# A rounding multiply moved from VectorE to GpSimd, with a deeper weight ring and two reordered steps

**Profiler page.** How to read it: one execution, slowest core, us unless ns; L and a number is a source line. 1 busy time by engine, 2 the same in 40 slices (tenths; PEclk the granted TensorE clock), 3 DMA queues, 4 the chain that set the end, 5 groups by cost and what they waited for, 6 DMA issues and landing times.

```text
span 1712.8 us, 30242 instructions; the slowest of 8 cores (1695.7 to 1712.8 us)
## 1 busy us (share of the span) xinstructions
PE 1508.5 (88%) x7416; PEld 674.1 (39%) x7416; DVE 1330.9 (78%) x2593; ACT 921.2 (54%) x1396; POOL 423.0 (25%) x803
## 2 busy tenths in 40 slices
PE   5899989899988797669999999999999999999886
PEld 2444444344433343224434434334434334334332
DVE  1267666567766568999999999989989989989954
ACT  5255554456654339985555555545545546546533
POOL 0112221222221122332233323324314313311101
PEclk9899999999998777879999999999999999999998
DMA  9856666546655854450111101101101101101101
GB/s 293 277 182 214 217 215 197 182 162 208 206 173 177 262 183 131 159 173 1 42 34 50 50 25 50 50 26 50 50 25 50 50 26 50 51 1 50 50 25 50
DMA packets 54717, 191.30 MB, mean 112 GB/s; under 512 B 6800, under 2 KB 6800, under 8 KB 54032
## 3 DMA queue, kind: packets, MB, share of 16 engines
q1 hardware_dynamic: 45840, 160.00, 29.4%
q0 software_dynamic: 8704, 29.37, 4.9%
HBM read 143.20 MB, written 46.14 MB: 111 GB/s over the span
## 4 chain that ended last, share of the span: by engine, by line
DVE 35%; PE 28%; issue 21%; ACT 6%; DMA 5%; DVEq 3%; POOL 1%; SPq 1%; ACTq 0%; POOLq 0%
DVE F_y L1125 7%; PE bank L605 6%; PE bank L760 6%; DVE F_y L1135 6%; DVE F_u L1207 4%; PE bank L543 4%; PE bank L724 4%; PE bank L589 3%; DVE F_Mn L1156 3%; PE bank L554 3%; ACT F_g L1450 2%; DVE F_hs L1115 2%; DVE F_bst L1232 2%; ACT W2st L1422 2%; DMA xTst_s<-xt 2%
## 5 line engine op out<-in xcount | busy, mean ns | idle before, releaser
L760 PE MATMUL bank<-W2q,F_g 128*128 128x512 fp8e4 x2048 | 493.9, 383 | 50.3 <-DVE F_xt L1222 32.5
L724 PE MATMUL bank<-F_xq,W1q 128*128 128x512 bf16 x2048 | 504.9, 392 | 23.9 <-DVE F_hs L1115 23.9
L760 PEld LDWEIGHTS bank<-W2q,F_g 128*128 128x128 bf16 x2048 | 198.2, 98 | 311.5 <-issue 92.3
L724 PEld LDWEIGHTS bank<-F_xq,W1q 128*128 128x128 fp8e4 x2048 | 204.1, 101 | 289.1 <-issue 86.6
L1450 ACT ACTIVATE F_g<-F_y,cbc 128x512 bf16<-128x512 f32 x256 | 184.0, 719 | 234.6 <-DVE F_y L1135 229.5
L1438 ACT ACTIVATE F_y<-F_hs,taps 128x512 f32<-128x512 f32 x256 | 184.4, 720 | 163.3 <-DVE F_hs L1115 84.2
L1115 DVE TENSOR_TENSOR F_hs<-bank,F_m 128x512 f32<-128x512 f32 x256 | 175.4, 685 | 62.6 <-PE bank L724 51.2
L1612 POOL COPY F_carry<-F_hs 128x2 f32<-128x2 f32 x224 | 140.5, 627 | 210.1 <-DVE F_hs L1115 210.1
L1135 DVE SCALAR_TENSOR_TENSOR F_y<-F_hs,taps,F_y 128x512 f32<-128x512 f32 (+1 forms) x256 | 190.2, 743 | 0.9
L1125 DVE SCALAR_TENSOR_TENSOR F_y<-F_hs,taps,F_y 128x512 f32<-128x512 f32 (+1 forms) x256 | 189.5, 740 | 0.0
L1606 POOL COPY F_hs<-F_carry 128x2 f32<-128x2 f32 x256 | 108.2, 424 | 299.6 <-DVE F_y L1135 299.6
(11 more groups left out here) (133 smaller groups left out, 1421.3 us busy)
## 6 DMA issues: line engine op xcount, KB each, us to landing
Wst<-w1t SPq DMA_DIRECT2D x64, 512.0 KB, 7.9
xr<-x SPq DMA_DIRECT2D x32, 512.0 KB, 4.6
s_xln<-xln POOLq DMA_DIRECT2D x32, 512.0 KB, 3.7
Wst<-w2t SPq DMA_DIRECT2D x32, 512.0 KB, 7.9
W2st<-w2t SPq DMA_DIRECT2D x32, 512.0 KB, 3.3
F_xt<-s_xln SPq DMA_DIRECT2D x32, 512.0 KB, 4.7
out<-F_xt SPq DMA_DIRECT2D x32, 512.0 KB, 2.9
xTst<-xt SPq DMA_DIRECT2D x24, 512.0 KB, 6.4
```

The source lines that it names most:

```text
L724: mm = pe.matmul(out=B[4 + n % 3][:].rearrange("p (j t) -> p j t", t=128), lhsT=W1q[:, s // 8, e8, (s % 8) * 128:(s % 8 + 1) * 128], rhs=F ...
L760: return pe.matmul(out=B[i][:], lhsT=g[:, cs, t0:t0 + 128], rhs=W2q[:, cs, (i % 2) * 512:(i % 2 + 1) * 512], start=(cs == 0), stop=(cs == ...
```

**Starting point.**

| what | before |
|---|---|
| times of three runs | 1717.29, 1789.37, 1898.59 us (median 1789.37) |
| profiled execution: its own time, its span | 1714.38 us, 1712.8 us |
| busy share | PE 88%, DVE 78%, ACT 54%, POOL 25% |
| L1207 DVE multiply, int8 out, x256 | 681 ns each |
| L1458 ACT cast int8 to bf16, x256 | 604 ns each |
| L1438 ACT centre tap, f32 to f32, 512 elements, x256 | 720 ns each |
| L1450 ACT SiLU, f32 to bf16, 512 elements, x256 | 719 ns each |
| L1537 POOL cast, 1024 elements, f32 to bf16, x16 | 1038 ns each |
| granted clock of TensorE, 450 to 600 us, 600 to 690 us, 900 to 1000 us | 0.88, 0.78, 1.00 |

**Computes.**

```python
scores = where(j > i, -inf, (X @ Wq.T + bq) @ (X @ Wk.T + bk).T / sqrt(E))
x = layernorm(X + softmax(scores, axis=-2) @ (X @ Wv.T + bv))
def bit_linear(x, w):                     # weights become -1, 0, 1 times a scale
    s = 127 / clip(max|x| per token, 1e-5);  xq = clip(round(x * s), -128, 127) / s
    t = 1 / clip(mean|w|, 1e-5);             wq = clip(round(w * t), -1, 1) / t
    return xq @ wq.T
h = silu(depthwise_conv1d(bit_linear(x, w1), conv_w, conv_b))   # 3 taps, H = 4096
out = layernorm(x + bit_linear(h, w2))
```

**Patch.** The multiply by the token scale runs on GpSimd into one of two f32 buffers; ScalarE adds the constant 12582912 in f32 and subtracts it in a second pass, into bf16. The w2 steps start one slot later (LAG 7). From stream tile 48 (step 16) on, the weight stream goes round six buffers, two of them new. In each attention step the transposes of xq follow the product of the softmax columns with the values, and GpSimd's queue issues the store of the transposed rows ahead of the other stores and the cast.

```diff
-    F_u8 = [ar.put(f"F_u8_{i}", [128, 2, 256], I8) for i in range(3)]
+    F_q = [ar.put(f"F_q{i}", [128, 2, 256], F32) for i in range(2)]
...
+    RING6 = 3 * NT
+    RING = [t % 4 if t < RING6 else (t - RING6 + 4) % 6 for t in range(len(STREAM))]
...
-    LAG = 6
+    LAG = 7
...
+            elif RING6 <= t < RING6 + 2:
+                sp.wait_ge(xcastp_done, NT)
             else:
-                before = STREAM[t - 4]
+                back = t - (4 if t < RING6 else 6)
+                before = STREAM[back]
...
+            if J % NT:
+                attend(J - 1)
             if J >= 3:
                 xq_transposes(J - 3)
-            if J % NT:
-                attend(J - 1)
...
-            step = w2_step_of(n + 2)
-            if step:
-                quantise(*step)
...
-        def to_bf16(c, k):
+        def round_rows(c, k):
             half, kk = divmod(k, 16)
             q = HCH * c + k
-            act.wait_ge(u8_done, q + 1)
-            act.copy(out=F_g[c % 2][:, 2 * kk:2 * kk + 2,
-                                    half * 256:(half + 1) * 256],
-                     in_=F_u8[q % 3][:]).then_inc(gq_done, 1)
+            act.wait_ge(scaled_done, q + 1)
+            act.activation(out=F_q[q % 2][:], in_=F_q[q % 2][:], func=AF.Identity,
+                           bias=magicc[:, 0:1], scale=1.0).then_inc(rounded_done, 1)
+            act.wait_ge(rounded_done, q + 1)
+            act.activation(out=F_g[c % 2][:, 2 * kk:2 * kk + 2,
+                                          half * 256:(half + 1) * 256],
+                           in_=F_q[q % 2][:], func=AF.Identity, bias=nmagicc[:, 0:1],
+                           scale=1.0).then_inc(gq_done, 1)
...
+            if J >= 5:
+                store_xqT(J - 5)
             if J and ternary_in(J - 1):
                 store_w8(ternary_in(J - 1)[1])
             if J < NT:
                 cast_xT(NT + J)
             if J >= 2:
                 store_xln(J - 2)
-            if J >= 5:
-                store_xqT(J - 5)
...
+        def quantise(c, k):
+            half, kk = divmod(k, 16)
+            q = HCH * c + k
+            if kk == 0:
+                pool.wait_ge(sbc_done, c + 1)
+                pool.wait_ge(g_done, HCH * (c + 1))
+            if q >= 2:
+                pool.wait_ge(gq_done, q - 1)
+            t0 = half * 256
+            pool.tensor_tensor(
+                out=F_q[q % 2][:],
+                in0=F_g[c % 2][:, 2 * kk:2 * kk + 2, t0:t0 + 256],
+                in1=F_sbc[c % 2][:, t0:t0 + 256].unsqueeze(1)
+                .to_broadcast([128, 2, 256]),
+                op=ALU.mult).then_inc(scaled_done, 1)
...
+            step = w2_step_of(n + 3)
+            if step:
+                quantise(*step)
```

More of the change, by code:

```diff
@@ L10 @@
 FP8 = mybir.dt.float8e4
-I8 = mybir.dt.int8
 AF = mybir.ActivationFunctionType
@@ L160, in build_program @@
     w8 = [ar.put(f"w8_{i}", [128, E], FP8) for i in range(2)]
+    Wst_x = [mem.nc.alloc_sbuf_tensor_at(f"Wst_x{i}", [128, E], F32,
+                                         offset=mem.base + OB + (154 + 4 * i) * KB)
+             for i in range(2)]
     ar = area(80, 104)
@@ L181, in build_program @@
     F_diag = ar.put("F_diag", [128, 4, 128], F32)
-    F_u8 = [ar.put(f"F_u8_{i}", [128, 2, 256], I8) for i in range(3)]
+    F_q = [ar.put(f"F_q{i}", [128, 2, 256], F32) for i in range(2)]
+    ar = area(200, 201)
     F_carry = ar.put("F_carry", [128, HCH, 2], F32)
@@ L271, in build_program @@
     sbc_done = signal("sbc_done")
-    u8_done = signal("u8_done"); gq_done = signal("gq_done")
+    scaled_done = signal("scaled_done"); rounded_done = signal("rounded_done")
+    gq_done = signal("gq_done")
     w2_mm = signal("w2_mm"); acc_mm = signal("acc_mm")
@@ L304, in build_program, with stream_tile @@
              for t in range(len(STREAM) + 1)]
-    B_SLOT = [t % 4 for t, item in enumerate(STREAM) if item[0] == "B"]
+    RING6 = 3 * NT
+    RING = [t % 4 if t < RING6 else (t - RING6 + 4) % 6 for t in range(len(STREAM))]
+    FILLS = [(4 if slot < 4 else 2) + RING[:t].count(slot) + 1
+             for t, slot in enumerate(RING)]
+    B_SLOT = [RING[t] for t, item in enumerate(STREAM) if item[0] == "B"]
+    def stream_tile(t):
+        return wload[RING[t]] if RING[t] < 4 else Wst_x[RING[t] - 4]
     MEAN1_STEP = 12
@@ L433, in load_stream @@
                 elif before[2] == "DVE":
-                    sp.wait_ge(abs_dve, N_DVE[t - 3])
+                    sp.wait_ge(abs_dve, N_DVE[back + 1])
                 else:
-                    sp.wait_ge(abs_act, N_ACT[t - 3])
+                    sp.wait_ge(abs_act, N_ACT[back + 1])
             src = w2_src(k - 32) if kind == "A" and k >= 32 else w1_src(k)
-            sp.dma_start(out=Wst[t % 4][:], in_=src).then_inc(wl_in[t % 4], 16)
+            sp.dma_start(out=stream_tile(t)[:], in_=src).then_inc(wl_in[RING[t]], 16)
         for f in range(ECH):
@@ L992, in magnitudes @@
             if kind == "A" and eng == "DVE":
-                dve.wait_ge(wl_in[t % 4], 16 * (4 + t // 4 + 1))
-                dve.tensor_reduce(out=pap[:, k:k + 1], in_=Wst[t % 4][:], axis=AX,
+                dve.wait_ge(wl_in[RING[t]], 16 * FILLS[t])
+                dve.tensor_reduce(out=pap[:, k:k + 1], in_=stream_tile(t)[:], axis=AX,
                                   op=ALU.add, apply_absolute_value=True
@@ L998, in make_ternary @@
         def make_ternary(k):
-            tile = Wst[B_SLOT[k]]
+            tile = wload[B_SLOT[k]] if B_SLOT[k] < 4 else Wst_x[B_SLOT[k] - 4]
             dve.wait_ge(w1mag_done, k + 1)
@@ L1196, in token_scales @@
                               op0=ALU.mult, op1=ALU.mult).then_inc(osc_done, 1)
[L1198 to L1212, removed]
         def residual(c, half, i):
@@ L1385, in stream_item @@
             kind, k, eng = STREAM[t]
-            tile = Wst[t % 4]
+            tile = stream_tile(t)
             if kind == "A" and eng == "ACT":
-                act.wait_ge(wl_in[t % 4], 16 * (4 + t // 4 + 1))
+                act.wait_ge(wl_in[RING[t]], 16 * FILLS[t])
                 act.activation(out=tile[:], in_=tile[:], func=AF.Abs,
@@ L1464, in copy_scales @@
             if c >= 2:
-                act.wait_ge(u8_done, HCH * (c - 1))
+                act.wait_ge(scaled_done, HCH * (c - 1))
             act.copy(out=F_sbc[c % 2][:], in_=B[7][:]).then_inc(sbc_done, 1)
@@ L1511, in scalar_program @@
             if step:
-                to_bf16(*step)
+                round_rows(*step)
             if n >= HCH and n % HCH == 3 and n // HCH <= NC:
```

**Outcome.** Faster: a run takes 0.66% less time than it did.

The changed kernel takes 1709.66 us (median) against 1718.94 us before, measured on the same chips: a ratio of 0.9934, 95% interval 0.9908 to 0.996. The predicted 1700 us was near by luck: the two terms that carried it were both wrong, and their errors cancelled.

What follows compares the result with a forecast made beforehand. TensorE was taken to set the second half's pace, 3.45 us a slot between boundaries. From 1717 us, minus 10 (first half), minus 10 (second-half boundaries) and plus 2 (later lag) gave 1699; predicted 1700 us, range 1640 to 1795.

Steps and rivals of the forecast that it cites:

- the two terms that carried it: First half, fewer ScalarE waits: minus 10 us; second half, one multiply less on VectorE at boundaries: minus 10 us.
- Two more buffers and the earlier stores should return 10 us: First half, 450 to 640 us: ScalarE waits 23.1 us for weight tiles and 14.2 for stores; 10 us of it returns.
- At boundaries it can return 5 to 6 us a chunk; I take 10 us of the 40: Second half, boundaries: VectorE's slot loses a 0.68 us multiply; some 40 us possible over seven chunks, only 10 taken.
- the wait for rounded rows behind a half boundary: Second half, half boundaries: TensorE waits 0.74 us for rounded rows because VectorE is late.
- ScalarE: near 2.9 us a slot, under 3.45: Second half: two ScalarE passes of about 0.72 us replace one of 0.60, and the slot stays under TensorE's 3.45.
- The doubt about GpSimd: Second half: GpSimd's multiply, 1.1 us undisturbed, nearly fits VectorE's 1.45 us free of two-input operations; slots 3.5 to 3.6 us.
- Exclusion for whole instructions: Second half: multiply and VectorE's two-input operations exclude each other; VectorE slot 4.0 us, time about 1790 us; slower: 0.32.
- The later lag adds about 2 us: Second half's w2 steps, started one slot later: adds about 2 us to the time.

**Why the prediction was near for the wrong reasons.**

**The main cause.** The time moved by only 0.66% because two larger moves nearly cancelled. The attention half ended 26.9 us earlier (621.2 to 594.3 us), since TensorE no longer waits at the transposes and runs the product behind them at a higher granted clock: putting them behind the value product, and nothing else, ended it 22.7 us earlier. The feed-forward half became 16.9 us longer (1085.0 to 1102.0 us), 10.9 us of that in six chunks on core 1 (754.3 to 765.2 us). That loss comes from the second ScalarE pass and the moved multiply together. With the multiply kept on VectorE, the second pass alone cost 17.6 us over six chunks; with one pass, moving the multiply to GpSimd alone cost 32.5, because it holds VectorE up there; with the multiply on VectorE and one pass the chunks took 754.8 us. With the attention part of the change alone the kernel took 0.9812 of the time before; with all of it, 0.9934.

**"Two more buffers and the earlier stores should return 10 us."** The size was wrong and the part was wrong. Those two alone gave a ratio of 0.9985, not resolved from 1, with the half ending 5.4 us early, and on top of the moved transposes they brought nothing. The prediction gave the order of the transposes no price at all, though the view of waits that it read held the row: TensorE waited 14.5 us between 450 and 640 us for the rows that it was to transpose (23.4 us over the whole half on core 1). The value product stood behind the transposes in TensorE's program and did not start until they had run, though it had little to wait for: put first, it waits 7.6 us over the half. A second part came unasked: behind such a wait the matmuls ran at a lower granted clock, so that the same 22 matmuls took 6.60 us (clock 0.74) before and 4.91 us (clock 1.00) with the transposes moved. The prediction went by ScalarE's waits for transfers instead (23.1 and 14.2 us), and ScalarE was not the engine that set the pace: with the transposes alone moved, ScalarE still waited 30.0 us for the stores, and the gain was there all the same.

**"At boundaries it can return 5 to 6 us a chunk; I take 10 us of the 40."** Nothing came back; six chunks took 765.2 us against 754.3. The multiply's 131.6 us (193 times 682 ns) did leave VectorE in that stretch, but its two taps, maximum and minimum grew by 64.6 us in all (for instance from 743 to 872 ns for the second tap). And the step that was to profit, the wait for rounded rows behind a half boundary, which the prediction put down to a late VectorE, was, in the trace of the kernel before, mostly not a wait for that multiply. ScalarE rounds behind its centre tap, and in the kernel before, the centre tap waited there for GpSimd's edge copy, 69.3 us in 24 waits over the six chunks. The edge copy stands in GpSimd's program behind the layer norm's scalars, and these wait for VectorE's statistics. These are ScalarE's wait in the six chunks, and two successive centre taps of its timeline, all before:

```profile
ACT F_y L1438 <- POOL F_hs L1606: 69.3, 24, 4.7
```

```profile
1216.54 0.72 ACT L1438 ACTIVATE F_y<-F_hs,taps 128x512 f32<-128x512 f32 x1 [1.37 <-POOL F_hs L1606]
...
1219.44 0.71 ACT L1438 ACTIVATE F_y<-F_hs,taps 128x512 f32<-128x512 f32 x1
```

No run moved the edge copy ahead, so what that would return stays open.

**"ScalarE: near 2.9 us a slot, under 3.45."** Right for a plain slot (2.65 us in the trace, 1180.42 to 1183.07) and false where it mattered. Behind a half boundary ScalarE also normalises. Its timeline of after:

```profile
1206.04 0.72 ACT L1433 ACTIVATE F_y<-F_hs,taps 128x512 f32<-128x512 f32 x1 [2.66 <-POOL F_hs L1605]
...
1207.28 0.71 ACT L1453 ACTIVATE F_q<-F_q,magicc 128x512 f32<-128x512 f32 x1
1208.08 0.72 ACT L1456 ACTIVATE F_g<-F_q,nmagicc 128x512 bf16<-128x512 f32 x1
1208.71 1.23 ACT L1470 ACTIVATE F_xt<-F_xt,F_nm,F_rs 128x1024 f32<-128x1024 f32 x1
1209.99 0.72 ACT L1433 ACTIVATE F_y<-F_hs,taps 128x512 f32<-128x512 f32 x1
```

The 2.66 us ahead of the first row are again the wait for GpSimd's edge copy. From there, from centre tap to centre tap, the slot takes 3.95 us without a gap, and the first pass adds 0.80 of it (1207.28 to 1208.08, as the second reads what the first wrote; the passes around them follow 0.61 to 0.63 us apart). Before, a slot with the same normalisation took 2.90 us (1216.54 to 1219.44). So such a slot went from under 3.45 us to above it, and TensorE follows: its products start 3.96 us apart there (1208.94 to 1212.90). With the multiply put back on VectorE, two passes took 772.4 us for six chunks and one pass 754.8. TensorE's waits of every kind were 72.6 and 62.4 us in them, those for rounded rows 29.1 and 17.7; the rest of the 17.6 us lies in the time of its matmuls (700.5 and 692.3 us) and was not traced further.

**The doubt about GpSimd.** The size of the multiply was right: 1.16 us undisturbed, 1.25 us on average, for an estimate of 1.1. Exclusion for whole instructions, which the prediction named as the strongest way to the other side, is what the trace shows: an operation of VectorE with two SBUF inputs that meets the multiply takes about 0.9 to 1 us longer (1.65 for 0.74 us, 1.39 for 0.41). The Trainium skill, SBUF — State Buffer, section "SBUF: two separate sides", says the same: "The shared pair is an exclusive lock, not a bandwidth split", also for VectorE operations with two SBUF inputs. The trace agrees (1.65 us beside a multiply of 1.20 us). What did not follow was the price of 1790 us. The multiply meets such an operation only in some slots, and VectorE's slack of 0.85 us (a slot of 3.45 less its own 2.60, as from 1223.53 to 1226.12 us) takes up most of a single meeting: between boundaries a slot stayed at 3.45 us, where the prediction had 3.5 to 3.6. How often they meet hangs on when ScalarE releases the buffer: with one pass and the multiply on GpSimd they met in most slots (second tap 1248 ns on average), and the kernel took 1737.04 us, slower than before. With two passes, moving the multiply to GpSimd gained 7.2 us over six chunks; with one pass it lost 32.5. The two costs therefore don't simply add, and of the change's second half the runs give the corners, not a share for each part.

**"The later lag adds about 2 us."** Right, as far as the runs part it from the f32 buffers: with the multiply on VectorE and one pass the stretch behind the last scale product is 1.7 us longer than before; the second pass and the multiply's move make it 3.4 in all (79.1 to 82.5 us).

**What to carry to other kernels.**

Read first which waits end on the engine that sets the pace, and give every edit that touches one of them a price, a swap of two lines too; a long wait of another engine may be worth nothing (30.0 us of store waits here were). A wait is followed back to its last link before a price is put on removing work ahead of it. An engine that is free on average can still set the pace in the few slots in which other work comes on top, so work moved to it is priced in those. A multiply moved to GpSimd beside a VectorE with operations on two SBUF inputs gives part of its time back, and how much depends on the phase at which it is released.

**What was not expected of the hardware.**

Taking a pass off ScalarE made the kernel slower (1737.04 against 1709.66 us; 1.0134 and 0.9934 of before), since it moved GpSimd's start to a point where the multiply delays a VectorE tap in most slots, over long stretches a locked pattern with a period of 3.50 us. The same multiply cost VectorE nothing where it fell beside an operation that reads one input from PSUM, or beside idle time (1.17 us, no tap lengthened). GpSimd's two-column copies show the other side of it: 0.19 us when free, up to 1.18 us behind VectorE.
